# Moving the phase-0 weight splitting to the end of each round, one chunk further ahead

## The chip, the cores and the metric

The kernel runs on one core of a Trainium2 chip. The metric is device time in microseconds (us) of one execution. TensorE (PE in the profile) multiplies matrices, VectorE (DVE) and ScalarE (ACT) work elementwise, GpSimd (POOL) and SyncE (SP) here mostly issue transfers. Each engine runs its own list of instructions strictly in the order written, and waits where an instruction names a semaphore.

## The reference

The input is 2048 tokens of width 512. Three layers follow each other, each on the layer-normalised x and each added to x: a feed-forward layer (weight 0.5), a gated linear attention, and the same feed-forward layer again (weight 0.5). The change touches only the first feed-forward pass over the first block of tokens. The feed-forward layer, cut to what matters:

```python
scores = softmax(x @ gate_w.T); topk_w, topk_idx = top_k(scores, 8)
flat   = w_e[:, inv_map]                        # (token, group, 8), zero where not chosen
scalar = flat.sum(-1)
soft   = softmax(where(flat == 0, -1e9, flat))
xg = x[:, None, :] + einsum('ngi,ghi->ngh', soft, mask_up_w)
g  = einsum('ngh,gih->ngi', xg, gate_proj_w)    # 8 groups x 352 rows
u  = einsum('ngh,gih->ngi', xg, up_proj_w)
d  = einsum('ngi,ghi->ngh', silu(g) * u, down_proj_w)
y  = einsum('ng,ngh->nh', scalar, d)
```

## The kernel before

The tokens are four blocks of 512. Each block passes the feed-forward layer twice, which gives eight phases; attention of a block is woven into phases 1, 2, 4 and 5. The 8 x 352 inner rows are 22 chunks of 128, and a phase is 22 rounds, one for each chunk c; n = 22 * phase + c numbers the rounds throughout.

Every large product is made from rounded parts: a weight w is split into a high part (w rounded) and a low part (w minus the high part), and three matrix products stand for one. **In phase 0 the kernel does this splitting itself.** For each chunk SP loads the raw gate and up weights into half of `raw_gu` (which lies in `b_all`), and the raw down weights into half of `raw_d` (in `k_all`). ACT copies them into the high part (`gu_hi`, `d_hi`), DVE subtracts to get the low part (`gu_lo`, `d_lo`), and POOL stores the finished `wt` and `dt` to scratch in memory (`store`, `store_d`), from where phases 1 to 7 load them. Seven 512 KB "slabs" of attention weights are split in the same rounds (`t_hi`, `t_lo`, raw data also in `k_all`, one buffer for all of them). There are two buffers of everything else, taken by turns by even and odd chunks: `wt`, `dt`, `raw_gu`, `raw_d`.

A chunk of `wt` also holds 256 columns that fold in `mask_up_w`: PE computes them (`masked`, L1140 and L1141), DVE masks them into `gt` (`m_mask`), ACT copies them (`m_top`), DVE subtracts in 32 rows (`m_rest`), which signals `m_ok`. PE needs `m_ok` for the last matmul of the gate product (`soft`, L1153). `store(c)` on POOL waits for it too.

A round on PE is: the last gate matmul of chunk c (L1153); 12 matmuls for up, and its last one (L1153 again); 12 matmuls of the down product of chunk c - 1 into four banks; in phase 0 `masked(c + 1)`, 8 matmuls; then 12 gate matmuls of chunk c + 1. ACT does silu, rounds the activation (`round_a`), and issues the small `s_bc` loads; DVE does the two products (`gate`) and the remainder (`rest_a`). Calls named `pieces` weave in the router of the next block; in phase 0 they hold work from round 9 on.

What the rounds wait for in phase 0 on ACT: `gu_hi(c)` waits until the raw weights have landed, until PE is done with chunk c - 2 (`u_ok`), and until the store of chunk c - 2 has landed (`st_w`, the buffer is the same). SP loads in one fixed order:

```python
def raw(c):
    wait(sp, gu_lo_ok, c - 1)       # gu_lo(c - 2) done
    sp.dma_start(raw_gu[...], wgu[half, j])
    wait(sp, d_lo_ok, c - 1)        # d_lo(c - 2) done
    sp.dma_start(raw_d[...], wdn[half, j])
def raw_slab(s):
    wait(sp, t_lo_ok, s)            # t_lo(s - 1) done
    sp.dma_start(raw_t, wat[s])
for c in range(2, CH):
    raw(c)
    if c % 2 == 0 and c // 2 - 1 < SLABS:
        raw_slab(c // 2 - 1)
    if c == 4:
        sp.dma_start(xr(2), x_t[2])
```

So slab s is loaded between the raw weights of chunks 2s + 2 and 2s + 3, and `t_lo(s)` runs in round 2s + 2. One 1024 KB block of x is loaded behind slab 1.

Of the kernel before, what the change touches and what calls it, by code (L numbers as in the profile page):

```python
# [27 lines left out]
CH = 2 * HALF  # L28
# [34 lines left out]
def build(nc, x, wgu, wdn, wat, w_gate, w_mup, w_gk1, w_gk2, bgk, wnorm, inv, c_id, c_mask, c_reset, c_iota, out):  # L63
    with ExitStack() as ctx:
# [125 lines left out]
        def wait(eng, s, v):  # L190
            if v > 0:
                eng.wait_ge(s, v)
# [13 lines left out]
        def group_rows(c):  # L206

            j, half = c // 2, c % 2
            ends = [r for r in range(32, P, 32) if (j * P + r) % I == 0]
            return [(half * (G // 2) + (j * P + r0) // I, r0, r1) for r0, r1 in zip([0] + ends, ends + [P])]  # L210
# [179 lines left out]
        def _(act):  # L390
            def copy(dst, src):
                return nc.scalar.activation(dst, src, ACT.Copy)  # L392

            def gu_hi(c):
                half = c % 2
                act.wait_ge(raw_gu_in[half], 16 * (c // 2 + 1))
                wait(act, u_ok, c - 1)
                wait(act, st_w[half], 16 * (c // 2))
                copy(wt[:, half, 0:GW], raw_gu[:, half, :]).then_inc(gu_hi_ok, 1)

            def d_hi(c):
                half = c % 2
                act.wait_ge(raw_d_in[half], 16 * (c // 2 + 1))
                wait(act, d_used, c - 1)
                wait(act, st_d[half], 16 * (c // 2))
                copy(dt[:, half, 0:D], raw_d[:, half, :]).then_inc(d_hi_ok, 1)

            def t_hi(s):
                act.wait_ge(raw_t_in, 16 * (s + 1))
                wait(act, st_t[s % 2], 16 * (s // 2))  # L410
                copy(tw[:, s % 2, 0:GW], raw_t).then_inc(t_hi_ok, 1)

            def m_top(c):
                act.wait_ge(m_raw_ok, c + 1)
                wait(act, u_ok, c - 1)
                wait(act, st_w[c % 2], 16 * (c // 2))
                copy(wt[:, c % 2, W_M:WW], m_raw).then_inc(m_top_ok, 1)
# [125 lines left out]
            def pieces(n):  # L543
                q, k = n // SLOTS, n % SLOTS
                if q in ATT:
                    attention(ATT[q], k, q)
                if q + 1 < PHASES:
                    router(q + 1, k)

            def load_s(n):  # L550

                p, c = n // CH, n % CH
                if c < 2:
                    act.wait_ge(st_s, 16 * (p + 1))
                for g, r0, r1 in group_rows(c):
                    act.dma_start(s_bc[r0:r1, n % 2, :], scr_s[p % 2, g, :].partition_broadcast(r1 - r0)).then_inc(s_in[n % 2], 16)

            def silu(n):
                act.wait_ge(g_ok, n + 1)
                wait(act, t1_ok, n)  # L560
                nc.scalar.activation(sig[:], GB[:], ACT.Silu).then_inc(sig_ok, 1)  # L561

            def round_a(n):
                act.wait_ge(t2_ok, n + 1)
                wait(act, d_used, n - 1)
                copy(a_hi[:, n % 2, :], act_t[:]).then_inc(a_hi_ok, 1)
# [16 lines left out]
                router(0, k)  # L583
            load_s(0)
            load_s(1)
            for p in range(PHASES):
                for c in range(CH):
                    n = p * CH + c
                    silu(n)
                    if p == 0 and 0 < c < CH - 1:  # L590
                        gu_hi(c + 1)
                    pieces(3 * n)
                    pieces(3 * n + 1)
                    round_a(n)
                    if n + 2 < PHASES * CH:
                        load_s(n + 2)
                    if p == 0:
                        d_hi(c)
                        if c % 2 == 0 and c // 2 - 1 in range(SLABS):
                            t_hi(c // 2 - 1)  # L600
                    pieces(3 * n + 2)
                    if p == 0 and c + 1 < CH:
                        m_top(c + 1)

        @block.vector
        def _(dve):
            def tt(dst, a, b, op):
                return nc.vector.tensor_tensor(dst, a, b, op)  # L608
# [12 lines left out]
            def gu_lo(c):  # L621
                half = c % 2
                dve.wait_ge(gu_hi_ok, c + 1)
                tt(wt[:, half, W_LO:W_M], raw_gu[:, half, :], wt[:, half, 0:GW].bitcast(F32), ALU.subtract).then_inc(gu_lo_ok, 1)

            def d_lo(c):
                half = c % 2
                dve.wait_ge(d_hi_ok, c + 1)
                tt(dt[:, half, D:2 * D], raw_d[:, half, :], dt[:, half, 0:D].bitcast(F32), ALU.subtract).then_inc(d_lo_ok, 1)

            def t_lo(s):
                dve.wait_ge(t_hi_ok, s + 1)
                tt(tw[:, s % 2, GW:2 * GW], raw_t, tw[:, s % 2, 0:GW].bitcast(F32), ALU.subtract).then_inc(t_lo_ok, 1)

            def m_mask(c):
                dve.wait_ge(m_mm, c + 1)
                wait(dve, m_ok, c)
                if c == 0:
                    dve.wait_ge(ld_mask, 16)
                tt(m_raw.rearrange("p (a c) -> p a c", a=2), W0[:, 0:2 * P].rearrange("p (a c) -> p a c", a=2),  # L640
                   mask[:, c // 2, :].unsqueeze(1).broadcast_to([P, 2, P]), ALU.mult).then_inc(m_raw_ok, 1)

            def m_rest(c):
                half = c % 2
                dve.wait_ge(m_top_ok, c + 1)
                rows = slice(E, E + HE)
                tt(wt[rows, half, W_M:WW], m_raw[rows, :], wt[rows, half, W_M:WW].bitcast(F32),
                   ALU.subtract).then_inc(m_ok, 1)
# [192 lines left out]
            def flush(p):  # L841
                xb = xr(BLK[p])
                dve.wait_ge(d_used, (p + 1) * CH)
                if p == phase_a(3):
                    dve.wait_ge(ld_x[4], 16)
                elif FINAL[p]:
                    dve.wait_ge(x2_ok, (BLK[p] + 1) * NT)
                else:
                    dve.wait_ge(ld_x[BLK[p]], 16)
                for i in range(NT):  # L850
                    nc.vector.scalar_tensor_tensor(xb[:, i, :], YB[i][:], 0.5, xb[:, i, :], ALU.mult, ALU.add).then_inc(x_ok, 1)

            def pieces(n):
                q, k = n // SLOTS, n % SLOTS
                if q == PHASES:
                    return
                if k == 2 and q:
                    flush(q - 1)
                if q in ATT:
                    attention(ATT[q], k, q)  # L860
                if q + 1 < PHASES:
                    router(q + 1, k)

            def gate(n):
                dve.wait_ge(u_ok, n + 1)
                wait(dve, a_lo_ok, n)
                dve.wait_ge(sig_ok, n + 1)
                tt(act_t[:], UB[:], sig[:], ALU.mult).then_inc(t1_ok, 1)
                dve.wait_ge(t1_ok, n + 1)
                dve.wait_ge(s_in[n % 2], s_fill(n))  # L870
                tt(act_t[:], s_bc[:, n % 2, :], act_t[:], ALU.mult).then_inc(t2_ok, 1)

            def rest_a(n):
                dve.wait_ge(t2_ok, n + 1)
                dve.wait_ge(a_hi_ok, n + 1)
                tt(a_lo[:, n % 2, :], act_t[:], a_hi[:, n % 2, :].bitcast(F32), ALU.subtract).then_inc(a_lo_ok, 1)
# [27 lines left out]
            m_rest(0)  # L904
            for k in range(37, SLOTS):
                router(0, k)
            for p in range(PHASES):
                for c in range(CH):
                    n = p * CH + c
                    if p == 0 and 0 < c < CH - 1:  # L910
                        gu_lo(c + 1)
                    gate(n)
                    pieces(3 * n + 1)
                    rest_a(n)
                    if p == 0:
                        d_lo(c)
                        if c % 2 == 0 and c // 2 - 1 in range(SLABS):
                            t_lo(c // 2 - 1)
                    pieces(3 * n + 2)
                    if p == 0 and c + 1 < CH:  # L920
                        m_mask(c + 1)
                        m_rest(c + 1)
                    pieces(3 * n + 3)
            flush(PHASES - 1)

# [334 lines left out]
```

## Time and profile before

| | |
|---|---|
| three runs | 1923.59 us median, 1919.8 to 1924.93 |
| the profiled execution | 1923.59 us, its span 1921.9 us |
| PE busy | 1871.7 us, 97% |
| DVE, ACT, POOL busy | 781.9, 507.0, 134.1 us |
| phase 0 rounds | from 53.35 us to about 283 us of the span |

The span is the time from the first to the last instruction of the profiled execution. A waiting engine is shown by the idle time before an instruction and by what released it. A transfer is shown by its issue on a queue (SPq, ACTq, POOLq) and by the time from issue to landing.

### The profile page before, as it was taken

Reading aid. Unit: us, or ns where it says so; the run is one execution under the profiler, and the core shown is the slowest. Engines: PE = TensorE matmul, PEld = TensorE weight load, DVE = VectorE, ACT = ScalarE, POOL = GpSimd, SP = SyncE. Lnnn points to the kernel's source line nnn. Section 1 sums busy time; section 2 is a strip of 40 time slices with the busy share of each in tenths; the row PEclk is TensorE's granted clock in tenths of the full one; section 3 lists DMA queues with packets and bytes.
Section 4 is the critical chain, followed back from the end, with each engine's and each line's share of the span. In section 5 each row is a group of like instructions: output and inputs, shape, how many; then the busy total and the mean of one; then the engine's idle time right before and its main releaser. Section 6 shows DMA issues by size and latency. Waiting matters only on the chain.

```text
span 1921.9 us, 23031 instructions
## 1 busy us (share of the span) xinstructions
PE 1871.7 (97%) x9024; PEld 1564.9 (81%) x9024; DVE 781.9 (41%) x1464; ACT 507.0 (26%) x780; POOL 134.1 (7%) x231
## 2 busy tenths in 40 slices
PE   4899999999999999999999999999999999999998
PEld 3778787888888888888888888888888888888887
DVE  4456644454343454323424455343454323423222
ACT  2333421343213332111311343213332111311111
POOL 0012110010000100000001010000100000000000
PEclk9899999999999999999999999999999999999999
DMA  4798876555575644576567564575644576567664
GB/s 146 250 352 330 296 285 255 191 191 170 174 249 186 211 165 165 193 242 230 203 222 271 192 216 171 170 249 186 211 165 165 195 245 233 198 220 253 222 238 162
DMA packets 95099, 416.38 MB, mean 217 GB/s; under 512 B 11760, under 2 KB 12144, under 8 KB 67984
## 3 DMA queue, kind: packets, MB, share of 16 engines
q1 hardware_dynamic: 56416, 291.29, 42.6%
q0 software_dynamic: 12336, 77.34, 10.3%
q10 hardware_dynamic: 26240, 46.28, 8.9%
q8 instruction: 73, 1.20, 0.2%
q14 instruction: 34, 0.28, 0.0%
HBM read 365.71 MB, written 49.15 MB: 216 GB/s over the span
## 4 chain that ended last, share of the span: by engine, by line
PE 91%; DVE 3%; ACT 2%; DMA 2%; issue 1%; SPq 1%; ACTq 0%; DVEq 0%
PE bank L932 26%; PE bank L934 26%; PE bank L933 26%; PE bank L1153 4%; PE bank L942 1%; PE bank L964 1%; PE bank L963 1%; PE bank L1082 1%; PE bank L1096 1%; DMA wt<-scr_w 1%; PE bank L1095 1%; PE bank L1088 1%; DMA b_all<-wgu 1%; DVE act_t L608 1%; PE bank L987 0%
## 5 line engine op out<-in xcount | busy, mean ns | idle before, releaser
L932 PE MATMUL bank<-x_hi,wt 128*128 128x512 f32 x1408 | 558.2, 396 | 4.1 <-DMA wt<-scr_w 2.7
L934 PE MATMUL bank<-x_lo,wt 128*128 128x512 f32 x1408 | 550.8, 391 | 0.0
L933 PE MATMUL bank<-x_hi,wt 128*128 128x512 f32 x1408 | 550.4, 391 | 0.0
L608 DVE TENSOR_TENSOR act_t<-bank,sig 128x512 f32<-128x512 f32 x176 | 121.6, 691 | 645.7 <-PE bank L1153 636.5
L932 PEld LDWEIGHTS bank<-x_hi,wt 128*128 128x128 f32 x1408 | 265.8, 189 | 57.5 <-DMA wt<-scr_w 3.6
L934 PEld LDWEIGHTS bank<-x_lo,wt 128*128 128x128 f32 x1408 | 265.3, 188 | 57.1
L933 PEld LDWEIGHTS bank<-x_hi,wt 128*128 128x128 f32 x1408 | 265.7, 189 | 52.3
L932 PE MATMUL bank<-dt,a_hi 128*128 128x512 f32 x704 | 279.5, 397 | 0.3 <-DVE a_lo L608 0.3
L934 PE MATMUL bank<-dt,a_hi 128*128 128x512 f32 x704 | 275.1, 391 | 0.0
L933 PE MATMUL bank<-dt,a_lo 128*128 128x512 f32 x704 | 274.3, 390 | 0.0
L561 ACT ACTIVATE sig<-bank 128x512 f32<-128x512 f32 x176 | 105.3, 598 | 503.2 <-PE bank L1153 503.2
L392 ACT ACTIVATE a_hi<-act_t 128x512 fp32r<-128x512 f32 x176 | 111.0, 631 | 373.5 <-DVE act_t L608 373.0
L608 DVE TENSOR_TENSOR a_lo<-act_t,a_hi 128x512 fp32r<-128x512 f32 x176 | 121.5, 690 | 156.8 <-ACT a_hi L392 156.7
L934 PEld LDWEIGHTS bank<-dt,a_hi 128*128 128x128 f32 x704 | 132.1, 188 | 28.5
L932 PEld LDWEIGHTS bank<-dt,a_hi 128*128 128x128 f32 x704 | 132.5, 188 | 26.5 <-issue 0.7
L933 PEld LDWEIGHTS bank<-dt,a_lo 128*128 128x128 f32 x704 | 132.4, 188 | 26.0
L1153 PE MATMUL bank<-softT,wt 128*128 128x512 f32 x352 | 139.0, 396 | 7.7 <-DVE wt L608 6.9
L608 DVE TENSOR_TENSOR act_t<-s_bc,act_t 128x512 f32<-128x512 f32 x176 | 121.9, 692 | 6.8 <-DMA s_bc<-scr_s 0.9
L1153 PEld LDWEIGHTS bank<-softT,wt 128*128 128x128 f32 x352 | 66.3, 189 | 25.4 <-DVE wt L608 10.8
L608 DVE TENSOR_TENSOR x_lo<-bank,x_hi 128x512 fp32r<-128x512 f32 x48 | 33.1, 689 | 51.1 <-ACT x_hi L392 51.1
L942 PE MATMUL bank<-ident,o_all 128*128 128x128 f32 x192 | 30.7, 286 | 19.9 <-DVE o_all L659 19.9
L932 PE MATMUL bank<-x_hi,tw 128*128 128x512 f32 x128 | 49.8, 389 | 0.0
(166 smaller groups left out, 1752.0 us busy)
## 6 DMA issues: line engine op xcount, KB each, us to landing
wt<-scr_w SPq DMA_DIRECT2D x154, 1152.0 KB, 5.2
dt<-scr_d SPq DMA_DIRECT2D x154, 512.0 KB, 5.2
s_bc<-scr_s ACTq DMA_DIRECT2D x128, 256.0 KB, 5.3
tw<-scr_t POOLq DMA_DIRECT2D x28, 1024.0 KB, 5.3
scr_w<-wt POOLq DMA_DIRECT2D x22, 1152.0 KB, 8.4
b_all<-wgu SPq DMA_DIRECT2D x22, 512.0 KB, 7.6
scr_d<-dt POOLq DMA_DIRECT2D x22, 512.0 KB, 6.1
scr_t<-tw POOLq DMA_DIRECT2D x7, 1024.0 KB, 7.7
```

The lines of the kernel that those rows point to most:

```text
L392: return nc.scalar.activation(dst, src, ACT.Copy)
L561: nc.scalar.activation(sig[:], GB[:], ACT.Silu).then_inc(sig_ok, 1)
L608: return nc.vector.tensor_tensor(dst, a, b, op)
L932: mm(dst, wh, xh, start=start, stop=False)
L933: mm(dst, wl, xh, start=False, stop=False)
L934: return mm(dst, wh, xl, start=False, stop=stop)
L942: ins = nc.tensor.transpose(b[:, cols(k)], xn[:, i % 2, cols(k)], ident[:])
L963: mm(W1[:, cols(i)], x_hi[:, s, kk, cols(i)], gate_s[:, kk, :], start=(kk == 0), stop=False)
L964: ins = mm(W1[:, cols(i)], x_lo[:, s, kk, cols(i)], gate_s[:, kk, :], start=False, stop=(kk == KC - 1))
L1082: ins = mm(W0[:, cols(i)], b_all[:, h, cols(i)], q_all[:, h, cols(i)], start=True, stop=True)
L1088: ins = mm(W0[:, cols(i)], k2t[:, i, :], vtz[:, i, h, :, :], start=True, stop=True)
L1153: return mm(b[:], m[:, c0:c0 + P], softT[:, p % 2, c % 2, :], start=False, stop=True)
```

## The change

In phase 0, ACT and DVE do the preparing of weights in another place of the round. Before, `gu_hi(c + 1)` and `gu_lo(c + 1)` stood at the start of round c, `d_hi(c)`, `d_lo(c)` and the slab's pair behind the rounding of the activation, and the mask's `m_top(c + 1)`, `m_mask(c + 1)` and `m_rest(c + 1)` at the end. Now all stand at the end, behind `pieces(3 * n + 2)`: on ACT `gu_hi(c + 2)`, `m_top(c + 1)`, `d_hi(c + 1)`, `t_hi`; on DVE `m_mask(c + 1)`, `m_rest(c + 1)`, `gu_lo(c + 2)`, `d_lo(c + 1)`, `t_lo`. So the gate and up weights are split for chunk c + 2 in place of c + 1, and the down weights for c + 1 in place of c; `d_hi(0)` and `d_lo(0)` go ahead of the rounds. The slab's number in a round is unchanged. No instruction is added or removed, and PE's, POOL's and SP's lists are the same.

```diff
@@ scalar
             load_s(0)
             load_s(1)
+            d_hi(0)
             for p in range(PHASES):
                 for c in range(CH):
                     n = p * CH + c
                     silu(n)
-                    if p == 0 and 0 < c < CH - 1:
-                        gu_hi(c + 1)
                     pieces(3 * n)
                     pieces(3 * n + 1)
                     round_a(n)
                     if n + 2 < PHASES * CH:
                         load_s(n + 2)
+                    pieces(3 * n + 2)
                     if p == 0:
-                        d_hi(c)
+                        if c + 2 < CH:
+                            gu_hi(c + 2)
+                        if c + 1 < CH:
+                            m_top(c + 1)
+                            d_hi(c + 1)
                         if c % 2 == 0 and c // 2 - 1 in range(SLABS):
                             t_hi(c // 2 - 1)
-                    pieces(3 * n + 2)
-                    if p == 0 and c + 1 < CH:
-                        m_top(c + 1)
@@ vector
+            d_lo(0)
             for p in range(PHASES):
                 for c in range(CH):
                     n = p * CH + c
-                    if p == 0 and 0 < c < CH - 1:
-                        gu_lo(c + 1)
                     gate(n)
                     pieces(3 * n + 1)
                     rest_a(n)
+                    pieces(3 * n + 2)
                     if p == 0:
-                        d_lo(c)
+                        if c + 1 < CH:
+                            m_mask(c + 1)
+                            m_rest(c + 1)
+                        if c + 2 < CH:
+                            gu_lo(c + 2)
+                        if c + 1 < CH:
+                            d_lo(c + 1)
                         if c % 2 == 0 and c // 2 - 1 in range(SLABS):
                             t_lo(c // 2 - 1)
-                    pieces(3 * n + 2)
-                    if p == 0 and c + 1 < CH:
-                        m_mask(c + 1)
-                        m_rest(c + 1)
                     pieces(3 * n + 3)
```

Round 4 on ACT before the change, behind its silu: `wt<-b_all` is `gu_hi(5)`, `a_hi` is `round_a(4)`, `dt<-k_all` is `d_hi(4)`, `tw<-k_all` is `t_hi(1)`, `wt<-gt` is `m_top(5)`; in brackets the semaphores that are waited for.

```order
L392 ACTIVATE wt<-b_all 128x1024 [waits st_w1,u_ok,raw_gu_in1]
L392 ACTIVATE a_hi<-act_t 128x512 [waits d_used,t2_ok]
L556 DMA s_bc<-scr_s 128x512
L392 ACTIVATE dt<-k_all 128x512 [waits st_d0,d_used,raw_d_in0]
L392 ACTIVATE tw<-k_all 128x1024 [waits raw_t_in]
L392 ACTIVATE wt<-gt 128x256 [waits st_w1,u_ok,m_raw_ok]
```

The same round on ACT after the change; `wt<-b_all` is now `gu_hi(6)` and `dt<-k_all` is `d_hi(5)`.

```order
L392 ACTIVATE a_hi<-act_t 128x512 [waits d_used,t2_ok]
L556 DMA s_bc<-scr_s 128x512
L392 ACTIVATE wt<-b_all 128x1024 [waits st_w0,u_ok,raw_gu_in0]
L392 ACTIVATE wt<-gt 128x256 [waits st_w1,u_ok,m_raw_ok]
L392 ACTIVATE dt<-k_all 128x512 [waits st_d1,d_used,raw_d_in1]
L392 ACTIVATE tw<-k_all 128x1024 [waits raw_t_in]
```

The gate and up copy has moved from the round's first place to just ahead of `m_top(5)`, so its three waits now stand ahead of the mask's copy.

Round 4 on DVE before the change: `gu_lo(5)`, the two gate products, `rest_a`, `d_lo(4)`, `t_lo(1)`, `m_mask(5)` (`gt<-bank`), `m_rest(5)` (`wt<-gt`).

```order
L608 TENSOR_TENSOR wt<-b_all,wt 128x1024 [waits gu_hi_ok]
L608 TENSOR_TENSOR act_t<-bank,sig 128x512 [waits sig_ok,a_lo_ok,u_ok]
L608 TENSOR_TENSOR act_t<-s_bc,act_t 128x512 [waits s_in0,t1_ok]
L608 TENSOR_TENSOR a_lo<-act_t,a_hi 128x512 [waits a_hi_ok,t2_ok]
L608 TENSOR_TENSOR dt<-k_all,dt 128x512 [waits d_hi_ok]
L608 TENSOR_TENSOR tw<-k_all,tw 128x1024 [waits t_hi_ok]
L608 TENSOR_TENSOR gt<-bank,q_all 128x256 [waits m_ok,m_mm]
L608 TENSOR_TENSOR wt<-gt,wt 32x256 [waits m_top_ok]
```

The same round on DVE after the change; `wt<-b_all` is `gu_lo(6)` and `dt<-k_all` is `d_lo(5)`.

```order
L609 TENSOR_TENSOR act_t<-bank,sig 128x512 [waits sig_ok,a_lo_ok,u_ok]
L609 TENSOR_TENSOR act_t<-s_bc,act_t 128x512 [waits s_in0,t1_ok]
L609 TENSOR_TENSOR a_lo<-act_t,a_hi 128x512 [waits a_hi_ok,t2_ok]
L609 TENSOR_TENSOR gt<-bank,q_all 128x256 [waits m_ok,m_mm]
L609 TENSOR_TENSOR wt<-gt,wt 32x256 [waits m_top_ok]
L609 TENSOR_TENSOR wt<-b_all,wt 128x1024 [waits gu_hi_ok]
L609 TENSOR_TENSOR dt<-k_all,dt 128x512 [waits d_hi_ok]
L609 TENSOR_TENSOR tw<-k_all,tw 128x1024 [waits t_hi_ok]
```

The mask's two instructions have moved ahead of the three subtractions, and the slab's subtraction `t_lo(1)` has become the last of the round.

## Rows read from the trace of the kernel before

**Rows 1.** The page: busy time, and the DMA engines' share in 40 slices.
```profile
span 1921.9 us, 23031 instructions
...
PE 1871.7 (97%) x9024; PEld 1564.9 (81%) x9024; DVE 781.9 (41%) x1464; ACT 507.0 (26%) x780; POOL 134.1 (7%) x231
...
DMA  4798876555575644576567564575644576567664
```

**Rows 2.** PE's waits, 60 to 286 us: in total, times, longest (us).
```profile
PE bank L1153 <- DVE wt L608: 6.9, 8, 2.0
```

**Rows 3.** Timeline of PE: start us, us, instruction, [idle before <- releaser]. L1153 opens each round.
```profile
82.89 0.50 PE L1153 MATMUL bank<-softT,wt 128*128 128x512 f32 x1
...
104.50 0.50 PE L1153 MATMUL bank<-softT,wt 128*128 128x512 f32 x1 [2.01 <-DVE wt L608]
...
106.01 0.63 PE L934 MATMUL bank<-x_lo,wt 128*128 128x512 f32 x1
...
115.85 0.39 PE L1153 MATMUL bank<-softT,wt 128*128 128x512 f32 x1
...
125.46 0.39 PE L1153 MATMUL bank<-softT,wt 128*128 128x512 f32 x1
...
135.09 0.39 PE L1153 MATMUL bank<-softT,wt 128*128 128x512 f32 x1
...
166.81 0.50 PE L1153 MATMUL bank<-softT,wt 128*128 128x512 f32 x1 [0.34 <-DVE wt L608]
...
177.44 0.40 PE L1153 MATMUL bank<-softT,wt 128*128 128x512 f32 x1
...
202.24 0.50 PE L1153 MATMUL bank<-softT,wt 128*128 128x512 f32 x1 [1.38 <-DVE wt L608]
```

**Rows 4.** Timeline of ACT: `gu_hi(5)`, and `m_top(5)` in the same round.
```profile
96.17 1.06 ACT L392 ACTIVATE wt<-b_all 128x1024 fp32r<-128x1024 f32 x1 [2.47 <-DMA b_all<-wgu]
...
103.58 0.42 ACT L392 ACTIVATE wt<-gt 128x256 fp32r<-128x256 f32 x1 [1.63 <-DVE gt L608]
```

**Rows 5.** Timeline of DVE: `m_rest(5)`, `gu_lo(6)`, `m_rest(6)`, `d_lo(6)`, `t_lo(2)`.
```profile
104.03 0.42 DVE L608 TENSOR_TENSOR wt<-gt,wt 32x256 fp32r<-32x256 f32 x1 [0.48 <-ACT wt L392]
106.61 1.23 DVE L608 TENSOR_TENSOR wt<-b_all,wt 128x1024 fp32r<-128x1024 f32 x1 [2.16 <-ACT wt L392]
...
114.22 0.42 DVE L608 TENSOR_TENSOR wt<-gt,wt 32x256 fp32r<-32x256 f32 x1 [0.49 <-ACT wt L392]
...
122.02 0.69 DVE L608 TENSOR_TENSOR dt<-k_all,dt 128x512 fp32r<-128x512 f32 x1
122.81 1.23 DVE L608 TENSOR_TENSOR tw<-k_all,tw 128x1024 fp32r<-128x1024 f32 x1
```

**Rows 6.** Timeline of SP's queue: slab 1, x and chunk 5; slab 3 and chunk 9.
```profile
81.63 0.33 SPq L234 DMA_DIRECT2D k_all<-wat  x1
82.00 0.62 SPq L271 DMA_DIRECT2D x_res<-x  x1
82.66 0.66 SPq L228 DMA_DIRECT2D b_all<-wgu  x1
...
124.06 0.33 SPq L234 DMA_DIRECT2D k_all<-wat  x1
124.44 1.08 SPq L228 DMA_DIRECT2D b_all<-wgu  x1
```

**Rows 7.** SP's loads into `b_all`, 60 to 190 us: who waited, and issue to landing.
```profile
  ACT wt L392: 2.5, 1
...
DMA to landing us min/median/max: 5.2/8.1/13.5
```

**Rows 8.** Timeline of POOL: the issue of `store(5)`.
```profile
104.99 0.53 POOL L306 DMA_DIRECT2D scr_w<-wt  x1 [2.28 <-DVE wt L608]
```

**Rows 9.** POOL's stores of `wt`, 60 to 275 us: issue to landing.
```profile
DMA to landing us min/median/max: 4.5/8.4/11.8
```

**Rows 10.** The page's row of PE's matmuls on `wt`, with its waits for loads.
```profile
L932 PE MATMUL bank<-x_hi,wt 128*128 128x512 f32 x1408 | 558.2, 396 | 4.1 <-DMA wt<-scr_w 2.7
```

## The prediction

> **What bounds the kernel now.** I read the page first [rows 1]: PE is busy for 1871.7 of 1921.9 us, so only PE's waits and PE's clock can give or cost time, and the DMA line shows 8 and 9 tenths in just the slices where phase 0 runs. Then PE's waits over the rounds of phase 0 [rows 2]: 6.9 us, eight times, all of one kind, the last gate matmul waiting for DVE's last step of the mask (`m_rest`). That is all that better placing can win there, with what the clock adds. Third, PE's timeline [rows 3]. The row 115.85 to 125.46 is a round with no wait, 9.61 us, and the next one to 135.09 takes 9.63 us: that is PE's work in a round. The round from 104.50 to 115.85 has the same work and takes 11.35 us: after its wait of 2.01 us the matmuls last 0.63 us (106.01) where others last 0.39 us, the lower of the two clock levels (1.2 and 2.4 GHz), and this costs 11.35 - 9.61 = 1.7 us. The wait of 1.38 us at 202.24 is a shorter one.
>
> Where that largest wait comes from is in ACT's timeline [rows 4]: `gu_hi(5)` sat idle for 2.47 us until the raw weights had landed. Their transfer was issued behind a slab and a block of x [rows 6] and took 13.5 us, the longest of the thirteen; the median is 8.1 and the shortest 5.2 us [rows 7]. So the raw load is the piece with the least slack, and I ask of each moved step what it does to the time between that load's issue and its use.
>
> **What moves, and what each move costs.** Nothing is added or removed, so all terms are waits.
>
> *The use comes earlier, relative to the round.* `gu_hi(c + 2)` now stands ahead of `m_top(c + 1)` in ACT's list, and ACT cannot pass it. Behind it in the list are `m_top`, `d_hi`, `t_hi` and the next silu; `m_top` feeds `m_rest`, and for that PE waits, with nothing else to do. Before, the same copy stood right after silu one round later, with most of a round of slack behind it.
>
> *The issue comes later, for six chunks.* SP's list is unchanged. Slab s is issued only when `t_lo(s - 1)` is done, and the raw weights of chunk 2s + 3 stand behind it. `t_lo(s - 1)` runs in round 2s, before as now, but has gone from the middle of DVE's work to its very end. For s = 1 to 6 this meets chunks 5, 7, 9, 11, 13 and 15. They are needed at the end of round 2s + 1, that is one round later. Before, they were needed after silu of round 2s + 2, two rounds later.
>
> The arithmetic, from the start R of `m_rest(2s + 1)` on DVE. It lasts 0.42 us, `gu_lo` 1.23, `d_lo` 0.69, `t_lo` 1.23 [rows 5]: 3.57. The slab is issued 0.02 us after `t_lo` ends (122.81 + 1.23 = 124.04, then 124.06) and the raw weights 0.38 us later [rows 5, 6]: 3.97. They land after 8.1 us, the median [rows 7]: 12.07. Then `gu_hi` 1.06, `m_top` to `m_rest` 0.45 (103.58 to 104.03), `m_rest` to PE 0.47 (104.03 to 104.50) [rows 3 to 5]: 14.05. R itself lies 1.63 us ahead of its round's first matmul (114.22 and 115.85). So the round lasts 14.05 - 1.63 = 12.4 us in place of 9.6.
>
> - Rounds 5 and 7: 2.8 us of wait each, 5.6.
> - Round 11 has 10.6 us of work, as router pieces lie in it (166.81 to 177.44): 1.8. Rounds 9 and 13 I put midway, at 10.1: 2.3 each, 4.6.
> - Round 3: the block of x stands between slab 1 and chunk 5. The issue comes 0.65 us later (81.63 to 82.66 in place of 124.06 to 124.44) and the landing takes the 13.5 us measured in that very place, 5.4 more [rows 6, 7]: 12.4 + 6.05 = 18.45, which is 8.85 over 9.6.
>
> Sum 20.85 us. Bounds of the landing: 5.2 us, the shortest, would make the round 9.5 us and the five waits nothing; 13.5 us would add 5.4 to each, 27 in all. In the new order the slab's store, the store of `dt` and the slab's load are all issued within some 1.5 us of the raw load, so I doubt the short end; I stay at 8.1.
>
> *Clock.* Each of the six waits is 1.8 us or longer. The one of 2.01 us cost 1.7 us after it; the one of 1.38 us is below all of them. I take 1.7 for each, 10.2 us; the bounds are 0 and, if an 8.85 us wait and the others leave twice as long a stretch behind, 20.
>
> *What is won back.* DVE's mask steps now stand ahead of the three subtractions, so a busy DVE no longer holds them up. Of the 6.9 us [rows 2] I keep 1.8 us (the first round's, and a remainder in the rounds with router pieces), and win 5.1, and with the 2.01 us wait its 1.7 us of clock: 6.8 us. What is late next in those places is `masked` on PE itself, which is work.
>
> *The start.* `d_hi(0)` stands ahead of the first silu, for which PE waits. It costs at most the length of such a step, 0.7 us [rows 5], and the same step is gone from the first round's way to `m_top(1)`. I take 0, bounds 0 and 0.7.
>
> *The end of phase 0.* `store_d(21)` is issued a round earlier and is off the queues when phase 1 fetches its first chunks. PE waits 2.7 us for those [rows 10]; I take 1.5 us of it as won, bounds 0 and 2.7.
>
> *Phases 1 to 7* have the same instructions in the same order: 0.
>
> **Sum.** 20.85 + 10.2 - 6.8 - 1.5 = 22.75, so +23 us. The profiled execution took 1923.59 us (span 1921.9), the same as the median of the runs. Forecast 1946 us.
>
> **The store.** `gu_hi(c + 2)` also waits until `store(c)` has landed, and this in every round. The store is issued 0.96 us after R (104.03 to 104.99) [rows 5, 8], then the landing, then 1.06 + 0.45 = 1.51 to the next R. That fits into 9.6 us if the store lands within 7.1 us; the median before is 8.4, the shortest 4.5 us [rows 9]. Before, other stores and loads were issued just ahead of it; now it is the first of its round's transfers. So I take it as landing in time, and the opposite as a rival.
>
> **Rivals.**
> 1. *The store's landing becomes the loop.* At the 8.4 us of [rows 9] each round takes 0.96 + 8.4 + 1.51 = 10.9 us, 1.3 more, in the 14 rounds or so that the slabs don't stretch: 18 us over the forecast, 1964 us. For it: the measured median and the DMA engines at 9 tenths. Against it: the store now goes first.
> 2. *The raw load lands fast and the change pays.* If it lands in 5.2 us, with x ahead of it in 8.1, the five waits vanish, round 3 keeps 18.45 - 5.4 - 9.6 = 3.5 us of wait and 1.7 of clock, and 6.8 + 1.5 are won: -3 us; if that one is hidden too, -8: 1916 to 1921, say 1917 us. It decides from a landing of about 5.3 us on (12.4 - 9.6 = 2.8 less than 8.1). For it: the load is all that SP issues then, and the shortest landing. Against it: the slab stands ahead of it in the same queue, and 8.1 is the middle of thirteen.
> 3. *The two balance.* Landing near 6.5 us: waits of 1.2 us in five rounds, too short for the clock, and round 3 as forecast: 6.0 + 8.85 + 1.7 - 8.3 = +8: 1931 us.
>
> Rival 2 has a rule on its side. The Trainium skill ("DMA: Bandwidth & Descriptors", section "Anatomy of one DMA") fits a transfer by itself as about 2.0 us and its bytes over 436 GB/s; an estimate from that page is 3.2 us for 512 KB, or 4.4 us with the slab ahead of it, and no wait would be left but that for x. The thirteen landings of 5.2 to 13.5 us [rows 7] disagree: these transfers don't run alone. The same page ("Queues, rings and completion order") has each DMA engine take the queues by turns, and the signal of a transfer wait for that engine's earlier writes in other queues too; that goes with landings longer than a transfer's own bytes need, and with the forecast.
>
> **How the numbers follow.** Forecast 0.66, its own range 1936 to 1958 (landing 7 to 10 us on average, clock 0.8 to 2.5 us a wait). Rival 1: 0.12. Rival 2: 0.12. Rival 3: 0.10. The range for 8 in 10 reaches into both sides, 1929 to 1964. A measurement can tell about 0.3% from no change, here 5.8 us: faster is below 1917.8, slower above 1929.4. Faster is most of rival 2: 0.11. Within: the rest of it and a part of rival 3: 0.07. Slower: 0.82.
>
> **What would show it.** In the profile after, ACT's `wt<-b_all` should sit idle for `b_all<-wgu` six times, some 25 to 35 us in all, where before it did so once; the gate's last matmul should wait for `m_rest` six times, in rounds opening 4, 6, 8, 10, 12 and 14, by 2 to 3 us and once by about 9, each with matmuls of 0.63 us behind it; SP should issue the slab right after `t_lo`. Even rounds should take 9.6 us and the clock's part. It is wrong if ACT waits for `scr_w<-wt` instead (rival 1), or if phase 0 has fewer waits than 6.9 us (rival 2). A change in phases 2 to 7 would fit none of this.

## The result

The changed kernel takes 1955.71 us (median of 5 runs, 1954.13 to 1959.58) against 1923.59 us (5 runs): 1.0177 times as long, 95% interval 1.0158 to 1.0196. It is 32 us slower. The forecast was 1946 us, +23. The profiled execution took 1957.55 us, 1.8 us above the median.

The page of the profile after, in the lines that answer to those of before:

```profile
span 1955.7 us, 23031 instructions
...
PE 1883.0 (96%) x9024; PEld 1574.8 (81%) x9024; DVE 782.0 (40%) x1464; ACT 506.6 (26%) x780; POOL 133.7 (7%) x231
...
DMA  4777777554565654557568555565545576567664
...
L1156 PE MATMUL bank<-softT,wt 128*128 128x512 f32 x352 | 140.3, 399 | 30.4 <-DVE wt L609 29.7
```

DVE, ACT and POOL are as busy as before. The DMA engines are less busy in the slices of phase 0 (7 in place of 8 and 9): the same bytes take longer. PE is 11 us busier with the same instructions, which is the lower clock, and its last matmul of a product, now L1156, stands idle for 30.4 us, 29.7 of them for DVE's `m_rest`.

PE's timeline shows where. These are matmuls that open rounds; behind the first two waits the next round's opening is shown too:

```profile
82.52 0.39 PE L1156 MATMUL bank<-softT,wt 128*128 128x512 f32 x1
...
99.55 0.80 PE L1156 MATMUL bank<-softT,wt 128*128 128x512 f32 x1 [7.26 <-DVE wt L609]
...
111.07 0.39 PE L1156 MATMUL bank<-softT,wt 128*128 128x512 f32 x1
...
125.66 0.80 PE L1156 MATMUL bank<-softT,wt 128*128 128x512 f32 x1 [4.82 <-DVE wt L609]
126.25 0.63 PE L935 MATMUL bank<-x_hi,wt 128*128 128x512 f32 x1
...
137.76 0.39 PE L1156 MATMUL bank<-softT,wt 128*128 128x512 f32 x1
...
151.87 0.80 PE L1156 MATMUL bank<-softT,wt 128*128 128x512 f32 x1 [4.34 <-DVE wt L609]
...
178.82 0.79 PE L1156 MATMUL bank<-softT,wt 128*128 128x512 f32 x1 [4.55 <-DVE wt L609]
...
205.01 0.50 PE L1156 MATMUL bank<-softT,wt 128*128 128x512 f32 x1 [3.93 <-DVE wt L609]
...
234.91 0.80 PE L1156 MATMUL bank<-softT,wt 128*128 128x512 f32 x1 [4.78 <-DVE wt L609]
```

Six waits, in the openings of rounds 4, 6, 8, 10, 12 and 14, and no other wait of this kind in phase 0; before there were eight [rows 2, 3]. The round from 111.07 took 14.59 us with its wait. The one behind it, from 125.66 to 137.76, took 12.10 us for 9.6 us of work: the matmul at 126.25 lasts 0.63 us, as after the wait of 2.01 us before [rows 3]. That is the lower clock: the granted clock was 1.00 from 113.25 to 123.77, ahead of the wait's end, and 0.53 from 125.66 to 131.00, behind it.

ACT's waits for transfers, 60 to 286 us, in total, times and longest, say who is late:

```profile
ACT wt L392 <- DMA b_all<-wgu: 43.1, 6, 9.7
ACT wt L392 <- DMA scr_w<-wt: 1.1, 1, 1.1
```

Before, the same `gu_hi` copy had waited for its raw weights once, for 2.47 us [rows 4, 7]. The chain through one of the six rounds, from the timelines of DVE, SP and ACT:

```profile
109.44 0.42 DVE L609 TENSOR_TENSOR wt<-gt,wt 32x256 fp32r<-32x256 f32 x1 [0.48 <-ACT wt L392]
109.89 1.23 DVE L609 TENSOR_TENSOR wt<-b_all,wt 128x1024 fp32r<-128x1024 f32 x1
111.03 0.68 DVE L609 TENSOR_TENSOR dt<-k_all,dt 128x512 fp32r<-128x512 f32 x1
111.63 1.22 DVE L609 TENSOR_TENSOR tw<-k_all,tw 128x1024 fp32r<-128x1024 f32 x1
...
125.19 0.42 DVE L609 TENSOR_TENSOR wt<-gt,wt 32x256 fp32r<-32x256 f32 x1 [6.63 <-ACT wt L392]
```

```profile
112.88 0.33 SPq L234 DMA_DIRECT2D k_all<-wat  x1
113.25 0.60 SPq L228 DMA_DIRECT2D b_all<-wgu  x1
```

```profile
123.79 1.06 ACT L392 ACTIVATE wt<-b_all 128x1024 fp32r<-128x1024 f32 x1 [7.26 <-DMA b_all<-wgu]
```

`t_lo` (`tw<-k_all`) ends at 112.85, the slab goes out at 112.88, the raw weights of chunk 7 at 113.25; they land after 10.5 us, `gu_hi(7)` starts at 123.79, and the next `m_rest` at 125.19 releases PE at 125.66. That is 16.2 us after R (109.44), where the forecast had 14.05.

### The profile page after: what moved, and what is told of

Read it like the earlier page. It is cut to its first block, busy times and chain, and to the rows that moved or that the text cites. A ratio compares the mean times of both kernels' runs of the same rounds, so it can differ in the third digit from the quotient of the medians.

```text
span 1955.7 us, 23031 instructions
## 1 busy us (share of the span) xinstructions
PE 1883.0 (96%) x9024; PEld 1574.8 (81%) x9024; DVE 782.0 (40%) x1464; ACT 506.6 (26%) x780; POOL 133.7 (7%) x231
## 4 chain that ended last, share of the span: by engine, by line
PE 90%; DMA 4%; DVE 2%; ACT 2%; issue 1%; SPq 1%; ACTq 0%; DVEq 0%; POOLq 0%
PE bank L935 26%; PE bank L937 26%; PE bank L936 26%; PE bank L1156 4%; DMA b_all<-wgu 3%; PE bank L945 1%; PE bank L967 1%; PE bank L966 1%; PE bank L1085 1%; PE bank L1099 1%; PE bank L1098 1%; PE bank L1091 1%; DVE wt L609 1%; DMA wt<-scr_w 1%; PE bank L977 0%
## 5 line engine op out<-in xcount | busy, mean ns | idle before, releaser
L935 PEld LDWEIGHTS bank<-x_hi,wt 128*128 128x128 f32 x1408 | 268.8, 191 | 57.9 <-issue 2.4
L936 PEld LDWEIGHTS bank<-x_hi,wt 128*128 128x128 f32 x1408 | 268.7, 191 | 53.2
L1156 PE MATMUL bank<-softT,wt 128*128 128x512 f32 x352 | 140.3, 399 | 30.4 <-DVE wt L609 29.7
L1156 PEld LDWEIGHTS bank<-softT,wt 128*128 128x128 f32 x352 | 67.0, 191 | 46.9 <-DVE wt L609 32.2
```

What stands on the lines that cost most here:

```text
L935: mm(dst, wh, xh, start=start, stop=False)
L936: mm(dst, wl, xh, start=False, stop=False)
L1156: return mm(b[:], m[:, c0:c0 + P], softT[:, p % 2, c % 2, :], start=False, stop=True)
```

## Experiments

Each kernel ran on one chip beside the kernel before, whose median there was 1921.45 to 1923.29 us; a ratio is always to that. "Waits" are PE's waits in phase 0's rounds.

**Only the slab's pair back in its old place.** In the changed kernel:

```diff
 # scalar: behind load_s            # vector: behind rest_a(n)
+if p == 0 and c % 2 == 0 and c // 2 - 1 in range(SLABS):
+    t_hi(c // 2 - 1)               # vector: t_lo(c // 2 - 1)
 pieces(3 * n + 2)
 ...
-    if c % 2 == 0 and c // 2 - 1 in range(SLABS):
-        t_hi(c // 2 - 1)           # vector: t_lo(c // 2 - 1)
```

> The changed kernel, with the slab's pair alone (t_hi, t_lo) back at its old place, behind the rounding of the activation and ahead of the mask's steps. Theory (SP's slab load, and the raw weights behind it, are late because t_lo is last): t_lo ends some 4.5 us earlier against m_rest, so the raw load is issued that much earlier; the five waits of 3.9 to 4.8 us go to 0 to 0.5 us, the one of 7.3 us to about 2.8; with their clock the time falls to 1918 to 1925 us. Rival (the raw load is slow because too much is in flight, whenever it starts): its landing grows as it moves towards the stores of the round before, and half or more of the waits stays, over 1938 us.

Measured: 1919.77 us, ratio 0.9983 (0.9973 to 0.9993). One pair of short steps per slab, moved within its round, takes back all of the loss. PE's and ACT's waits, 60 to 286 us:

```profile
PE bank L1156 <- DVE wt L609: 4.4, 4, 3.0
...
ACT wt L392 <- DMA scr_w<-wt: 10.7, 6, 5.4
```

Nobody waits for `b_all` any more, and five of the six waits fell to 0.8 us or less, about as the theory had it. Its number for the first wait (about 2.8, measured 3.0) came out by luck: that wait was to be for the raw weights, but these had landed at 92.76, and ACT's copy waited 5.4 us for the store of `wt`, which landed at 93.58. The store, as the condition for reusing the buffer, is the prediction's first rival; without it the wait would have been some 0.8 us shorter, an estimate from the two landings.

The run does not part a late issue from a slow landing. The five raw loads without x went out 3 us or more earlier against their round's opening, and they also landed in 4.6, 4.9, 4.6, 5.1 and 6.4 us, where the changed kernel has 9.8 to 10.5: they now start 3.5 us or more ahead of the slab's store. The next experiments take the two apart.

**Only SP's list altered.** The raw weights of an odd chunk go ahead of the slab:

```diff
 raw(c)
-if c % 2 == 0 and c // 2 - 1 < SLABS:
-    raw_slab(c // 2 - 1)
+if c == 2:
+    raw_slab(0)
+elif c % 2 == 1 and (c - 3) // 2 in range(1, SLABS):
+    raw_slab((c - 3) // 2)
```

On the changed kernel:

> The changed kernel with SP's list alone altered: slab s (from 1 on) is loaded behind the raw weights of chunk 2s + 3 in place of ahead of them, so these no longer stand behind the wait for t_lo. Theory: all six waits of the last gate matmul vanish, and the lower clock with them: 1955.7 - 29.7 - about 12 = 1914 us, faster than the kernel before by some 9. Rival (contention in the queues or the landing of the store becomes the wait instead): ACT's wt copy then waits for scr_w<-wt or for b_all<-wgu by 1 to 2 us in most rounds, 1925 to 1945 us.

On the kernel before:

> The kernel before with the same alteration of SP's list. Theory: there the raw weights of odd chunks were late only once (the 2.01 us wait behind the block of x, and 1.7 us of clock), so it wins 2 to 4 us, 1919.5 to 1922 us, and the other waits of 0.2 to 1.4 us stay, as they come from DVE's order. Rival (the slab's place is worth as much there as in the changed kernel): under 1917 us.

Measured: the changed kernel with it takes 1914.13 us, ratio 0.9949 (0.9934 to 0.9965), faster than the kernel before. Two repeats of it beside later kernels gave 0.9957 (0.9943 to 0.9971) and 0.9956 (0.9943 to 0.9970):

> The changed kernel with the slab behind the odd chunk in SP's list, once more, beside the kernel with two more edits and on the same chip: 1914 us as before, 0.5% under the kernel before.

> The changed kernel with the slab behind the odd chunk alone, beside the kernel with held loads and on the same chip: 1914 to 1915 us, 0.45% under the kernel before; the start of phase 1 waits 1 to 2 us for wt<-scr_w.

The kernel before with it takes 1920.49 us, ratio 0.9988 (0.9977 to 0.9999). In the changed kernel so altered, PE's waits for the mask, 60 to 286 us, and the time from issue to landing of SP's loads into `b_all`, 60 to 230 us:

```profile
PE bank L1158 <- DVE wt L611: 1.6, 2, 0.9
```

```profile
DMA to landing us min/median/max: 7.3/9.4/11.4
```

The raw loads are still slow (before, 60 to 190 us: 5.2/8.1/13.5 [rows 7]), but those of the odd chunks go out a round earlier and nobody waits for them. So a slow landing costs nothing where the issue is early enough. A part of what the rival expected came too: ACT waits for the stores of `wt`, 10.8 us in all, in seven places. PE feels the longest of these, 3.3 us: behind it stands the wait of 0.9 us.

On the kernel before, the wait of 2.01 us went as forecast, and the kernel won 2.3 us (0.12%, by the interval 0.2 to 4.4 us), at the low end of the 2 to 4 expected. The other waits did not just stay: one of 2.33 us came at 123.45, for a slab that now landed late, and together they were 8.4 us in place of 6.9.

**Only the gate and up split back in its old place**, one chunk ahead at the round's start:

```diff
 silu(n)
+if p == 0 and 0 < c < CH - 1:
+    gu_hi(c + 1)                   # vector: gu_lo(c + 1), ahead of gate(n)
 ...
-    if c + 2 < CH:
-        gu_hi(c + 2)               # vector: gu_lo(c + 2)
```

> The changed kernel with gu_hi and gu_lo alone back at the start of the round and one chunk ahead only (their old place); mask, dt and slab steps stay at the end. Theory (it takes both: a late issue and the early use ahead of m_top): the raw load is issued as late as in the changed kernel and lands after 10 us, but its use stands behind silu a round later, away from m_top; ACT may wait up to 2 us there, PE next to nothing: 1916 to 1924 us. Rival (the late slab alone makes the loss, wherever the copy stands): waits of 2 us or more in the same six rounds, over 1935 us.

Measured: 1922.97 us, ratio 1.0005 (0.9994 to 1.0017). The raw weights land as late as in the changed kernel (those of chunk 7 13.1 us after round 5 opens, there 12.7), and yet there is no loss. PE's waits and ACT's wait, 60 to 286 us:

```profile
PE bank L1143 <- DVE wt L609: 5.7, 2, 5.4
...
ACT wt L392 <- DMA b_all<-wgu: 16.4, 5, 8.0
```

ACT waits 16.4 us for `b_all`, but in five places away from `m_top`. I had expected up to 2 us each; the longest was 8.0 us, behind the block of x. PE feels that one (5.4 us, at L1143, `masked`, which waits for `gu_lo`), where I had expected next to nothing, and with 1.7 us of lower clock behind it, it eats most of what the new order of DVE's mask wins. So it takes both: the late issue (the slab) and the early use (the copy ahead of `m_top`). Taking away either ends the loss.

**The slab's store one round later on POOL:**

```diff
 store_d(c)
-if c % 2 == 1 and c // 2 - 1 in range(SLABS):
-    store_t(c // 2 - 1)
+if c % 2 == 0 and c // 2 - 2 in range(SLABS):
+    store_t(c // 2 - 2)
```

> The changed kernel with POOL's store of each slab one round later, so that this 1024 KB store no longer starts together with the raw load that PE ends up waiting for. Theory (the raw load landed in 10 us in place of 8.1 because the slab's store, dt's store, the slab and three raw loads are in flight together): the landing falls to 7.5 to 8.5 us, the five waits from 3.9 to 4.8 us down to 2 to 3, in all 11 us or so less with their clock: 1940 to 1946 us. Rival (what goes ahead in SP's own queue, the 512 KB slab, sets the landing): waits unchanged within 0.5 us, 1953 to 1957 us.

Measured: 1929.29 us, ratio 1.0029 (1.0016 to 1.0042): 26 us less than the changed kernel, more than twice what was expected. SP's loads into `b_all`, 60 to 230 us, in the changed kernel:

```profile
DMA to landing us min/median/max: 8.0/11.0/12.7
```

and with the store a round later, with PE's waits from 60 to 286 us:

```profile
DMA to landing us min/median/max: 6.3/8.0/10.9
...
PE bank L1156 <- DVE wt L609: 12.5, 6, 5.4
```

The direction is the theory's: the slab's 1024 KB store, started 0.1 us ahead of the raw load, was what drew its landing out. For the five loads without x the landings went from 10.5, 10.0, 10.3, 9.8 and 9.8 us (10.1 on average) to 8.1, 6.3, 6.7, 7.0 and 6.4 (6.9): I had expected 7.5 to 8.5. The waits fell by 29.7 - 12.5 = 17.2 us. The rest is clock: four of the six waits came below 2 us, and the rounds after the waits are longer by 4.5 us in all in place of 12.7.

Why the store costs that much, the DMA engines show. From the issue of chunk 7's raw weights to their landing, in the changed kernel and with the store a round later (the last three columns are the granted clock, the busy share of the DMA engines and GB/s):

```profile
113.25:123.77 10.52, 7.59 (x38) 6.08 (x36) 2.50 (x4) 0.63 (x1) 0.42 (x1) 1.00 0.99 367
```

```profile
111.68:119.78 8.10, 7.59 (x38) 6.08 (x36) 2.50 (x4) 0.66 (x2) 0.00 (x0) 1.00 0.98 366
```

The engines are full in both. At 367 GB/s the store's 1024 KB take 2.9 us, an estimate; 3.2 us less were measured. So these landings are set by how many bytes are under way together.

**The block of x behind chunk 16** (`if c == 4` becomes `if c == 16` in SP's list):

> The changed kernel with the 1024 KB block of x loaded behind chunk 16 in place of behind slab 1. Theory: the first wait (7.26 us) becomes like the other five, 4.3 to 4.8 us, 2 to 3 us less: 1952 to 1954 us, and the other waits stay. Rival (the block of x costs nothing, the first wait is long for the start's reasons): no change, 1955.7 us.

Measured: 1952.36 us, ratio 1.0159 (1.0142 to 1.0176). The first wait is 4.14 us in place of 7.26, the others are as in the changed kernel (3.8 to 5.0): 3 us for x, as the theory had it. This rests on the traces; the time alone can't be told from the changed kernel's 1.0177 (1.0158 to 1.0196).

**PE kept busy in three of the waits:**

```diff
+if p == 0 and c in (4, 6, 8):
+    for i in range(24 if c == 4 else 16):
+        mm(W1[:], x_hi[:, 0, 0, 0:P], x_hi[:, 0, 1, :], start=True, stop=True)
 soft(GB, 0, p, c).then_inc(g_ok, 1)
```

> The changed kernel with 24 extra matmuls of 128x512 on PE ahead of the last gate matmul of round 4 and 16 each ahead of that of rounds 6 and 8, into a bank that nobody reads then (5.5 and 3.6 us of work at full clock, inside waits of 7.3, 4.8 and 4.3 us). Theory (rounds 4, 6 and 8 take 11.5, 12.1 and 12.6 us in place of 9.6 only because PE had stood idle and runs at the lower clock): they take 9.6 to 9.8 us, 7 us less in all: 1948 to 1950 us, with waits of 1 to 2 us left ahead of them. Rival (those rounds are long for another reason, such as ACT or DVE being late): they stay at 11.5 to 12.6 us, 1955 us.

Measured: 1951.71 us, ratio 1.0144 (1.0120 to 1.0168). This interval too overlaps that of the changed kernel, so the argument goes by the rounds in the trace. Only part of the expectation came: waits of 2.42, 0.54 and 2.33 us were left, where 1 to 2 were expected. Round 6, behind 0.54 us, took 9.75 us in place of 12.10; rounds 4 and 8 still took 11.32 and 11.36. Put together with rounds of the other kernels that have 9.6 to 9.8 us of work, the idle time before a round and that round's length:

| idle before, us | 0.54 | 0.63 | 2.01 | 2.33 | 2.33 | 2.35 | 2.42 | 3.00 | 4.34 | 4.82 | 7.26 |
|---|---|---|---|---|---|---|---|---|---|---|---|
| round, us | 9.75 | 9.76 | 11.35 | 9.74 | 11.36 | 11.35 | 11.32 | 11.34 | 12.63 | 12.10 | 11.52 |
| kernel | PE kept busy | slab store later | before | before, SP's list | PE kept busy | slab store later | PE kept busy | slab pair back | changed | changed | changed |

So the lower clock behind a wait comes from the idle time. It costs 1.6 to 2.9 us in these rounds, and not in step with the wait: the longest, 7.26 us, cost 1.9. One wait of 2.33 us went by without it (the granted clock was 1.00 from 123.45 to 133.19). What decides between the two cases at about 2.3 us is not settled by these runs.

**Two more edits on the changed kernel with SP's list altered**, the fastest so far: `d_hi(0)` and `d_lo(0)` behind the first `round_a` and `rest_a`, and POOL's first two slab loads for attention held back:

```diff
+    pool.wait_ge(u_ok, CH + 1)     # ahead of load_t(t, S_V) in t == 0
 load_t(t, S_V)
```

> The changed kernel with the slab behind the odd chunk in SP's list, and two more edits: d_hi(0) and d_lo(0) behind the first rounding of the activation in place of ahead of the rounds, and the first two loads of attention weights held back until PE has done the first up product of phase 1. Theory (what was left of PE's waits were 3.35 us for the first silu, of which d_hi(0) is 0.6 to 0.7, and 2.07 us for wt<-scr_w at the start of phase 1, whose transfer runs together with those 2 MB): 1.5 to 2.7 us under the kernel with the slab edit alone. Rival (the wait for wt<-scr_w comes from the store of chunk 21 and d's load, not from the attention weights): 0 to 0.7 us under it.

Measured: 1916.81 us, ratio 0.9968 (0.9957 to 0.9979), not faster but 2 us slower by the medians than without them on the same chip (1914.71), though both waits they were aimed at went. That for `wt<-scr_w`, 1.2 to 2.1 us before, went to none. The first silu's went from 3.36 us to 1.43, but only 0.7 of that is the edit: with the same start another profiled execution of the kernel without the edits, and the changed kernel, show 2.10. In their place came, from the timelines of PE and ACT:

```profile
75.84 0.80 PE L1161 MATMUL bank<-softT,wt 128*128 128x512 f32 x1 [2.69 <-DVE wt L613]
```

```profile
73.97 1.06 ACT L395 ACTIVATE wt<-b_all 128x1024 fp32r<-128x1024 f32 x1 [5.13 <-DMA scr_w<-wt]
```

With `d_lo(0)` late, SP sends chunk 2's down weights, slab 0 and chunk 3's weights 5 us later, just ahead of `store(1)`, which then takes 10.2 us to land; `gu_hi(3)` waits for it with `m_top` behind. At the opening of round 9 PE waits another 2.07 us, again behind a copy that waits for a store of `wt` (10.5 us to land). It is the prediction's first rival, real in these two places.

Without that edit, only the loads held back:

> The changed kernel with the slab behind the odd chunk and the first two loads of attention weights held back until the first up product of phase 1; d_hi(0) and d_lo(0) stay ahead of the rounds. Theory (holding the loads takes the wait for wt<-scr_w away, and the waits of 2.69 us in round 2 of the kernel with all three edits came from d_lo(0) alone): no wait at the start of phase 1 and none before round 9, 1912 to 1914 us. Rival (the 2.69 us come from something that the held loads or chance bring): a wait of 2 us or more again before round 9, 1916 us.

Measured: 1913.46 us, ratio 0.9951 (0.9939 to 0.9964), beside 0.9956 (0.9943 to 0.9970) for the kernel with SP's list alone: the wait for `wt<-scr_w` is gone and the one at round 2's opening does not come back, but the two kernels can't be told apart. Both beat the kernel before by 0.4 to 0.5%.

## Why the prediction was right, and where it was short

*The mechanism.* Raw load late behind the slab, its use early ahead of `m_top`, six rounds: the trace shows the six waits in the six named places, and each half has been taken away by itself (the slab's pair, SP's list, the copy's place). This part is shown.

*The size of the waits is the step that missed.* The forecast had 20.85 us, measured are 29.7. Within it the first wait was put too high (8.85, measured 7.26; its raw load landed in 12.3 us, not 13.5) and the other five far too low: 12.0 against 22.4 us. The chain around the landing was right: R to issue 3.97 forecast, 113.25 - 109.44 = 3.81 measured; landing to PE 1.98 against 1.9. Nearly the whole error is in the landing, 8.1 us taken from the median of [rows 7], 10.1 measured; the rest is that rounds 9 and 13 have 9.8 us of work and not 10.1. I had written that the slab's store, `dt`'s store and the slab's load would all start near the raw load, and had used that only against the short end. Moving the store away gave 6.9 us: the median of before mixes loads with other neighbours. The trace of before could have warned me: the five loads behind a slab, those of chunks 7 to 15, landed in 8.0, 10.5, 7.6, 10.4 and 8.1 us there, 8.9 on average, and the median was taken over all thirteen.

*Clock.* 10.2 us forecast. Against the rounds of the kernel without waits (SP's list altered), rounds 4, 6, 8, 10, 12 and 14 are longer by 1.9, 2.5, 2.9, 1.4, 1.7 and 2.3 us: 12.7. Five of the six waits were about twice the 2.01 us from which I took 1.7, or more; but the clock's part does not follow a wait's length (the longest cost 1.9), so the 1.7 from one round was a rough price.

*What is won back.* 6.8 us forecast, with 1.8 us of the waits kept for a remainder. All 6.9 us went, and 1.7 of clock: 8.6. The mask steps ahead of the subtractions are a gain by themselves; that is why two of the kernels above are faster than before.

*The start.* The first silu is waited for 2.10 us, 1.43 before, so `d_hi(0)` costs the 0.7 us of its upper bound; the wait of 0.77 us at the next round's opening is gone. The two cancel: 0, as taken.

*The end of phase 0.* 1.5 us forecast, measured 2.7 - 1.8 = 0.9, which is no more than this wait scatters: it was 2.1, 1.2 and 1.1 us in the three profiled executions of the kernel with SP's list altered.

*Sum of what was measured*: 29.7 + 12.7 - 8.6 = 33.8 us. By the timelines rounds 1 to 21 grew by 33.4 us (from 63.25 and 63.31 to the opening of round 22 at 282.85 and 316.29), and the spans by 33.8 (1955.7 - 1921.9). So the three terms account for the loss to about half a microsecond. The forecast's errors in part cancelled: waits and clock were short by some 11 us, the gain by 1.8, and within the waits the first was 1.6 too high.

*The rivals.* The stores of `wt` landed in time in the changed kernel but for one wait of 1.1 us on ACT, ahead of the slabs' rounds; nothing is ahead of them in their round. Issue to landing, 60 to 300 us:

```profile
DMA to landing us min/median/max: 4.5/5.0/6.3
```

Before it was 4.5/8.4/11.8 [rows 9]. Where loads are issued close by it again, as in two of the experiments, a store took 10.2 to 10.6 us in three places, and the first rival came true there. A landing of 5.2 us for the raw load, as in rival 2, never came in the changed kernel; with the slab's pair back it did (4.6 to 5.1 us in four rounds).

The Trainium skill ("DMA: Bandwidth & Descriptors", section "Anatomy of one DMA") has a fit for one transfer that GpSimd issues, a transfer's bytes over 436 GB/s and 2.0 us. GpSimd's stores of `wt`, 1152 KB, nearly alone, make 2.0 + 2.7 = 4.7 us by it, an estimate, and this trace agrees: most took 4.5 to 5.1 us. The raw load of 512 KB, which SP issues and which ran in company, took 9.8 to 10.5 us, three times the 3.2 us that the fit would give, an estimate.

## What to carry to other kernels

When a step moves within its engine's list, look at whose queue is waiting for its signal, and what stands behind that wait there: here the step itself was harmless, and a load that has nothing to do with it stood behind in SP's list. Put a load that is needed soon ahead of a load with a later condition, and leave a copy that may wait for a transfer out of the way to the step that PE needs. Take the landing of a moved transfer from a place in the trace with the same neighbours, and where there is none, price it by all the bytes that start with it, at the rate that the trace shows for full DMA engines (here some 360 GB/s).

## What the runs showed that was not expected

- One 1024 KB store started 0.1 us ahead of a 512 KB load was worth 3.2 us of that load's landing (10.1 to 6.9 us, the mean of five), and with the waits and the clock 26 us of the kernel's time.
- The same store of 1152 KB lands in 5.0 us in one order of issue and in 8.4 in another (medians), with the same bytes per round.
- Three of four waits between 2.3 and 2.5 us, and the one of 2.01 us, cost 1.6 to 1.8 us more through the clock; waits of 0.5 to 0.6 us cost nothing more. So the cost of a late transfer jumps: the waits fell by 17.2 us in the kernel with the later slab store, the time by 26.
